# A grouped-query attention stage: dividing the probabilities before they are transposed instead of dividing the output

## The edit

The probabilities are multiplied by the inverse of their row sums on ScalarE, in place, before they are transposed. For each unit VectorE inverts the sums (`invert`) and ScalarE then multiplies (`normalise`); the transposes wait for that. The probabilities have three buffers instead of two. The spreading of the sums on TensorE, its copy on ScalarE and the multiplication of the output on VectorE are gone. ScalarE now copies the high part of the output from PSUM, and the subtraction that gives the low part moves from GpSimd to VectorE.

```diff
@@ -1652,11 +1652,9 @@
 def unit_slots(pairs, loops):
 
 
-    early = {1: [("RB", -1)], 7: [("RB", 0)]}
     late = {5: [("WO", -1, 0)], 6: [("WO", -1, 1)], 10: [("WO", 0, 0)], 11: [("WO", 0, 1)]}
     product = {0: (-1, 0, 1), 1: (-1, 1, 3), 2: (-1, 3, 5), 3: (-1, 5, 8), 5: (0, 0, 1), 6: (0, 1, 2), 7: (0, 2, 4)}
     leave = {4: -1, 8: 0}
-    recip = {0: -1, 5: 0}
     prepare = [(0, 0), (0, 1), (0, 2), (0, 3), (0, 4), (0, 7), (0, 8), (0, 9), (1, 1), (1, 2), (1, 3), (1, 4), (1, 7), (1, 9)]
     work = [("PROJ", t) for t in range(NT)] + [("QT", r) for r in range(6)]
     slots = []
...
@@ -1692,6 +1688,7 @@
     NQ = 6
     p = unit_plan(2 * L)
     T_BANK_, O_BANK_, W_BANK_ = 4, 6, 7
+    RING_ = 3
     slots = unit_slots(2 * L, L)
     weights_at, output_weights_at = 13, 9
 
...
@@ -1699,11 +1696,10 @@
     WH, WL = A.take("WH", [P, wcols], F32R), A.take("WL", [P, wcols], F32R)
     rawo = A.take("rawo", [P, 2, D])
     WOH, WOL = A.take("WOH", [P, 2, 2, D], F32R), A.take("WOL", [P, 2, 2, D], F32R)
-    probs = A.take("probs", [P, 2, 2 * HALF])
+    probs = A.take("probs", [P, RING_, 2 * HALF])
     negmax = A.take("negmax", [P, 2, 2])
-    rsum, rinv = A.take("rsum", [P, 4, 2, 4]), A.take("rinv", [P, 4, 2, 4])
+    rsum, rinv = A.take("rsum", [P, 4, 2]), A.take("rinv", [P, 4, 2])
     OH, OL = A.take("OH", [P, 2, HALF], F32R), A.take("OL", [P, 2, HALF], F32R)
-    OF, RB = A.take("OF", [P, 2, HALF]), A.take("Rb", [P, HALF])
     QH, QL = A.take("QH", [P, 3, T], F32R), A.take("QL", [P, 3, T], F32R)
     CH, CL = A.take("CH", [P, 3, HALF], F32R), A.take("CL", [P, 3, HALF], F32R)
     KH, KL = A.take("KH", [P, 2, T], F32R), A.take("KL", [P, 2, T], F32R)
...
@@ -1730,18 +1726,16 @@
     def probs_view(u):
         n = (p.tile[u] + 1) * P
         if p.short[u]:
-            return probs[:, u % 2, :].rearrange("p (h k) -> p h k", h=2)[:, :, 0:n]
-        return probs[:, u % 2, 0:n].rearrange("p (h k) -> p h k", h=2)
+            return probs[:, u % RING_, :].rearrange("p (h k) -> p h k", h=2)[:, :, 0:n]
+        return probs[:, u % RING_, 0:n].rearrange("p (h k) -> p h k", h=2)
 
     def probs_block(u, h, k):
         at = (h * HALF if p.short[u] else 0) + k * P
-        return probs[:, u % 2, at:at + P]
+        return probs[:, u % RING_, at:at + P]
 
     def bank_wait(pe, ev):
 
-        if ev[0] == "RB":
-            pe.wait_ge(s.rbc, ev[1] + 1)
-        elif ev[0] == "WO":
+        if ev[0] == "WO":
             pe.wait_ge(s.acc, 2 * ev[1] + ev[2] + 1)
         elif ev[0] == "PROJ":
             pe.wait_ge(s.mul, 3 * (ev[1] * NT + ev[2] + 1))
...
@@ -1814,11 +1808,6 @@
                 rope(0, t)
             weights_low(1)
             for w in slots:
-                if w.leave is not None:
-                    g = w.leave
-                    pool.wait_ge(s.oh, g + 1)
-                    nc.gpsimd.tensor_tensor(OL[:, g % 2, :], OF[:, g % 2, :], OH[:, g % 2, :].bitcast(F32),
-                                            ALU.subtract).then_inc(s.ol, 1)
                 for ev in w.late:
                     if ev[0] == "PROJ":
                         rope(ev[1], ev[2])
...
@@ -1844,12 +1833,7 @@
                 nc.scalar.activation(WOH[:, i % 2, :, :], rawo[:, :, :], ACT.Copy).then_inc(s.woh, 1)
 
             def late(ev):
-                if ev[0] == "RB":
-                    act.wait_ge(s.rb, ev[1] + 1)
-                    if ev[1] > 0:
-                        act.wait_ge(s.om, ev[1])
-                    nc.scalar.activation(RB[:, :], c.PS[:, W_BANK_, :], ACT.Copy).then_inc(s.rbc, 1)
-                elif ev[0] == "PROJ":
+                if ev[0] == "PROJ":
                     _, i, n = ev
                     act.wait_ge(s.tm, i * NT + n + 1)
                     if i >= 3 and n == 0:
...
@@ -1876,19 +1860,25 @@
 
             def exps(u):
                 act.wait_ge(s.max, u + 1)
-                if u >= 2:
-                    act.wait_ge(s.tr, p.part_end[u - 2])
-                g, tq = p.quad[u], p.tile[u] % 4
-                if g >= 4 and u % UNITS in (0, 4):
-                    act.wait_ge(s.recip, g - 3)
+                if u >= RING_:
+                    act.wait_ge(s.tr, p.part_end[u - RING_])
+                if u >= 4:
+                    act.wait_ge(s.recip, u - 3)
                 if p.short[u]:
                     for h in range(2):
                         nc.scalar.activation(probs_view(u)[:, h, :], score_view(u)[:, h, :], ACT.Exp,
                                              bias=negmax[:, u % 2, h:h + 1],
-                                             accum_out=rsum[:, g % 4, h, tq:tq + 1]).then_inc(s.exp, 1)
+                                             accum_out=rsum[:, u % 4, h:h + 1]).then_inc(s.exp, 1)
                 else:
                     nc.scalar.activation(probs_view(u), score_view(u), ACT.Exp, bias=negmax[:, u % 2, 0:1],
-                                         accum_out=rsum[:, g % 4, p.head[u], tq:tq + 1]).then_inc(s.exp, 1)
+                                         accum_out=rsum[:, u % 4, 0:1]).then_inc(s.exp, 1)
+
+            def normalise(u):
+
+                act.wait_ge(s.recip, u + 1)
+                for h in range(2 if p.short[u] else 1):
+                    v = probs_view(u)[:, h, :] if p.short[u] else probs[:, u % RING_, 0:(p.tile[u] + 1) * P]
+                    nc.scalar.activation(v, v, ACT.Copy, scale=rinv[:, u % 4, h:h + 1]).then_inc(s.norm, 1)
 
             ln_scalar(act, nc, c, s)
             weights_high(0)
...
@@ -1900,21 +1890,22 @@
                 late(("QT", 0, r))
             weights_high(1)
             exps(0)
+            normalise(0)
             for w in slots:
-                for ev in w.early:
-                    late(ev)
+                if w.leave is not None:
+                    g = w.leave
+                    act.wait_ge(s.pv, g + 1)
+                    if g >= 2:
+                        act.wait_ge(s.wo, 2 * (g - 1))
+                    nc.scalar.activation(OH[:, g % 2, :], c.PS[:, O_BANK_, :], ACT.Copy).then_inc(s.oh, 1)
                 for v in w.exps:
                     exps(v)
                 if w.u is not None:
                     for m in range(p.part_end[w.u - 1] if w.u else 0, p.part_end[w.u]):
                         if m % 2 == 0:
                             turned(m)
-                if w.leave is not None:
-                    g = w.leave
-                    act.wait_ge(s.om, g + 1)
-                    if g >= 2:
-                        act.wait_ge(s.wo, 2 * (g - 1))
-                    nc.scalar.activation(OH[:, g % 2, :], OF[:, g % 2, :], ACT.Copy).then_inc(s.oh, 1)
+                for v in w.exps:
+                    normalise(v)
                 for ev in w.late:
                     late(ev)
                 if w.u is not None:
...
@@ -1986,28 +1977,30 @@
                 late(("PROJ", 0, t))
             for r in range(NQ):
                 late(("QT", 0, r))
+            def invert(u):
+                dve.wait_ge(s.exp, p.exp_end[u])
+                if u >= 4:
+                    dve.wait_ge(s.norm, p.exp_end[u - 4])
+                h = 2 if p.short[u] else 1
+                nc.vector.reciprocal(rinv[:, u % 4, 0:h], rsum[:, u % 4, 0:h]).then_inc(s.recip, 1)
+
             largest(0)
             largest(1)
+            invert(0)
             for w in slots:
-                if w.leave is not None:
-                    g = w.leave
-                    dve.wait_ge(s.pv, g + 1)
-                    dve.wait_ge(s.rbc, g + 1)
-                    if g >= 2:
-                        dve.wait_ge(s.ol, g - 1)
-                    nc.vector.tensor_tensor(OF[:, g % 2, :], c.PS[:, O_BANK_, :], RB[:, :], ALU.mult).then_inc(s.om, 1)
                 if w.u is not None:
                     for m in range(p.part_end[w.u - 1] if w.u else 0, p.part_end[w.u]):
                         if m % 2 == 1:
                             turned(m)
+                if w.leave is not None:
+                    g = w.leave
+                    dve.wait_ge(s.oh, g + 1)
+                    nc.vector.tensor_tensor(OL[:, g % 2, :], c.PS[:, O_BANK_, :], OH[:, g % 2, :].bitcast(F32),
+                                            ALU.subtract).then_inc(s.ol, 1)
+                for v in w.exps:
+                    invert(v)
                 for v in w.scores:
                     largest(v)
-                if w.recip is not None:
-                    g = w.recip
-                    dve.wait_ge(s.exp, p.exp_end[UNITS * (g // 2) + (UNITS - 1 if g % 2 else 3)])
-                    if g >= 4:
-                        dve.wait_ge(s.rb, g - 3)
-                    nc.vector.reciprocal(rinv[:, g % 4, :, :], rsum[:, g % 4, :, :]).then_inc(s.recip, 1)
                 for ev in w.late:
                     late(ev)
 
...
@@ -2054,7 +2047,7 @@
             def turn(u):
                 for m in range(p.part_end[u - 1] if u else 0, p.part_end[u]):
                     _, h0, h1, k0, k1 = p.parts[m]
```

(22 more changed lines are left out.)

## The program it belongs to

```python
def _L1_attn_ref(x, Wq, Wkv, Wo):
    HQ, HK, DH = (32, 8, 64)
    ...
    q = q * cos + _rotate_half(q) * sin
    k = k * cos + _rotate_half(k) * sin
    scores = jnp.einsum('bhqd,bhkd->bhqk', q, k) * scale
    causal = jnp.triu(jnp.ones((T, T), bool), 1)
    scores = jnp.where(causal, -jnp.inf, scores)
    attn = jax.nn.softmax(scores.astype(jnp.float32), axis=-1).astype(x.dtype)
    out = jnp.einsum('bhqk,bhkd->bhqd', attn, v)
    out = out.transpose(0, 2, 1, 3).reshape(B, T, HQ * DH)
    return out @ Wo
```

## Where the time went without the edit

| What | Value |
| --- | --- |
| Time, median of 3 runs | 2590.24 us (2590.11 to 2594.38) |
| Profiled execution: its own time, its span | 2588.67 us, 2586.5 us |
| TensorE matmul busy (PE) | 2394.8 us (93%) |
| VectorE busy (DVE) | 1670.0 us (65%) |
| ScalarE busy (ACT) | 1270.9 us (49%) |
| GpSimd busy (POOL) | 498.5 us (19%) |

### Its profile

The page is one execution under the profiler, slowest core; times in us unless marked ns, Lnnn a source line. Parts: engine busy times, 40 slices in busy tenths (PEclk is TensorE's granted clock), DMA queues, the critical chain, the costliest instruction groups (busy, mean ns, idle before and its releaser), DMA issues. The chain is left out here.

```text
span 2586.5 us, 45678 instructions
## 1 busy us (share of the span) xinstructions
PE 2394.8 (93%) x16428; PEld 1923.7 (74%) x16428; DVE 1670.0 (65%) x3254; ACT 1270.9 (49%) x2618; POOL 498.5 (19%) x623
## 2 busy tenths in 40 slices
PE   6999999999999889999999998799997888899799
PEld 5988889888898776666666665588886667666587
DVE  6666665666666676656666565676675447677667
ACT  3554544545444436556655565343435223577543
POOL 3022010220111023212222110122212212321021
PEclk9999999999999899999999999899998878999899
DMA  2000000000000111001000000111101010011011
GB/s 64 17 4 16 20 4 16 4 16 20 4 0 1 39 33 33 22 24 28 20 20 22 17 17 1 38 48 49 43 31 25 15 44 15 21 25 36 21 44 42
DMA packets 37872, 61.96 MB, mean 24 GB/s; under 512 B 9280, under 2 KB 19600, under 8 KB 36560
## 3 DMA queue, kind: packets, MB, share of 16 engines
q1 hardware_dynamic: 37728, 60.03, 8.1%
HBM read 45.99 MB, written 1.05 MB: 18 GB/s over the span
## 5 line engine op out<-in xcount | busy, mean ns | idle before, releaser
L377 DVE TENSOR_REDUCE negmax<-PS 128x1 f32<-128x1024 f32 x128 | 156.8, 1225 | 193.0 <-PE PS L273 193.0
L357 ACT ACTIVATE PTH<-PS 128x512 fp32r<-128x512 f32 x256 | 139.2, 596 | 250.7 <-PE PS L290 250.7
L163 PE MATMUL PS<-XTH,WH 128*128 128x512 f32 x624 | 254.1, 407 | 7.9 <-POOL DL L902 4.0
L163 PE MATMUL PS<-XTL,WH 128*128 128x512 f32 x624 | 248.8, 399 | 0.0
L163 PE MATMUL PS<-XTH,WL 128*128 128x512 f32 x624 | 248.8, 399 | 0.0
L1981 DVE COPY PT<-PS 128x512 f32<-128x512 f32 (+3 forms) x176 | 93.9, 534 | 217.7 <-PE PS L2061 216.7
L1039 DVE SCALAR_TENSOR_TENSOR X<-PS,G,X 128x256 f32<-128x256 f32 x448 | 185.2, 476 | 3.6 <-PE PS L163 3.6
L934 ACT ACTIVATE HH<-HF 128x512 fp32r<-128x512 f32 x124 | 78.4, 632 | 196.0 <-DVE HF L1023 182.0
L389 DVE TENSOR_TENSOR PTL<-PS,PTH 128x512 fp32r<-128x512 f32 x256 | 163.9, 682 | 11.9 <-ACT PTH L357 11.9
L2061 PE MATMUL PS<-ident,probs 128*128 128x128 f32 x1152 | 158.7, 274 | 1.8 <-ACT PT L1873 1.8
L304 PE MATMUL PS<-PTH,VH 128*128 128x256 f32 x512 | 150.9, 295 | 1.9 <-DVE X L420 1.9
(11 more groups left out here) (319 smaller groups left out, 6871.8 us busy)
## 6 DMA issues: line engine op xcount, KB each, us to landing
raw<-f_wgu SPq DMA_DIRECT2D x54, 256.0 KB, 2.6
raw<-a_w SPq DMA_DIRECT2D x8, 1024.0 KB, 4.8
rawd<-f_wd SPq DMA_DIRECT2D x54, 128.0 KB, 2.5
rawo<-a_wo SPq DMA_DIRECT2D x16, 256.0 KB, 2.6
CH<-QH SPq DMA_DIRECT2D x32, 128.0 KB, 2.3
CL<-QL SPq DMA_DIRECT2D x32, 128.0 KB, 2.3
raw<-a_w SPq DMA_DIRECT2D x8, 384.0 KB, 3.0
WE<-f_w SPq DMA_DIRECT2D x1, 3072.0 KB, 12.9
```

The source lines that it names most:

```text
L163: mm = nc.tensor.matmul(out, a[la], b[rb], start=start and n == 0, stop=stop and n == len(parts) - 1)
L357: nc.scalar.activation(p.pt(p.units[n], j, nb), c.PS[:, T_BANK + m % 2, 0:nb * P] .rearrange("p (b q) -> p b q", q=P), ACT.Copy).then_inc( ...
L377: nc.vector.tensor_reduce(c.negmax[:, n % RING:n % RING + 1], unit_scores(c, p, n), AX.X, ALU.max, negate=True).then_inc(s.max, 1)
```

## Forecast, written ahead of the run

TensorE was taken to bound the attention, busy 601.76 of 631 us. Removing spreadings saves 3 us per pair, new waits of 2 to 4 us repay it: likely +0.1 per pair, +2 in all, 2592 us, range 2562 to 2624.

## On the chip

About level: a run takes 0.22% less time than it did.

The kernel with the change takes 2585.68 us (median of 20 runs, 2581.19 to 2588.02) against 2591.53 us before (20 runs), a ratio of 0.9978 with a 95% interval of 0.9971 to 0.9985: faster by 5.9 us. The profiled executions, 2585.19 and 2588.67 us, lie 3.5 us apart.

The account below looks back on a forecast made before the run.

Parts of the forecast that it names:

- +1.5: Changed attention: upper end of the predicted net change per pair, -1 to +1.5 us, likely +0.1.
- What the spreadings were worth: TensorE's path: two spreadings of sums removed per pair, about 1.5 us each, 3 us per pair, 48 us in all.
- What the second pass costs ScalarE: ScalarE passes over all probabilities again: 11.8 us more per pair, giving 33.7 us against TensorE's about 35.4.
- What is given back: TensorE waits 2 to 4 us per pair for late multiplications and the serial loop, paying back the 3 us almost entirely.
- the sign: Whole kernel: likely +2 us, slightly slower; chances 0.36 for faster, 0.22 for no change, 0.42 for slower.
- the value picked: TensorE's waits per pair at the likeliest net: 3 us of removed spreadings paid back, plus 0.1 us.
- the forecast change of +2 us: Whole kernel: likely net of +0.1 us per pair, +2 us in all, for 2592 us.
- Where it is given back: TensorE waits in the last long units and where ScalarE also evicts queries and keys; pairs with projections lose less.
- The serial loop of exponential, inversion and maximum: ScalarE and VectorE: inversion (0.20 us) before the next maximum (1.015 us) makes one loop of some 2.5 us per long unit.

## Afterwards

### Why the prediction was wrong

The prediction was 2592 us, a hair slower; the kernel became 5.9 us faster. The range, 2562 to 2624 us, held the time, but its ends do not all follow from the terms: waits of 2 to 4 us per pair less 3 us of removed work give -1 to +1 us and not +1.5, and -1 us in each of sixteen pairs is 2574 us and not 2562.

**Main cause of the outcome.** The change removes 46 us of TensorE work, with the waits ahead of it, from the path and gives 40 of it back in new hand-offs between the engines. With the spreading of the sums on TensorE and ScalarE's copies of it alone left out, the kernel took 2545.98 us, 46.1 us less than before. Each further part of the change then costs: the output's path over ScalarE and VectorE with the third buffer 6.2 us (2552.16), the inversion of every unit's sums 3.8 us (2555.91, within the intervals), the multiplication on ScalarE 29.8 us (2585.68). Per loop of two pairs, the distance at which the same matmul comes back: 80.93 us, minus 6.03, plus 1.25, plus 0.52, plus 3.33, is 80.00. Eight such loops give 48, 10, 4 and 27 us, within some 4 us of the times; the rest lies at the start and the end of the attention. The sizes hold for this order of adding: a gap between two units that the output's path had lengthened from 2.84 to 3.42 us is back at 2.87 us with the multiplication, while its neighbours grow.

**What the spreadings were worth: right.** I took 1.5 us for each from its duration and the wait ahead of it, 48 us in all. Removing them alone measured 46.1 us, putting them back beside the change as work that nothing uses 45.6 us. An item of the bounding engine, with its wait, was worth its whole price.

**What the second pass costs ScalarE: right.** I took 11.8 us per pair from the exponentials and expected 33.7 us of ScalarE per pair. The trace after has 191.6 us of multiplication in sixteen pairs, 12.0 each, and ScalarE is busy for 65.24 of 80 us, 32.6 per pair.

**What is given back: mis-sized, and this turned the sign.** I expected TensorE to wait 2 to 4 us per pair for the late multiplication and for the loop of exponential, inversion and maximum, and put the likeliest at the price of the spreadings plus 0.1 us, about 3.1. Multiplication and inversions together measured (80.00 - 76.15) / 2 = 1.93 us per pair in the loop, and 33.5 us or 2.1 per pair in the kernels' times (2585.68 against 2552.16): the low end of the expected waits, and 1.0 to 1.2 us below the value picked. The output's path, which the sum had put at nothing, cost 0.63 us per pair in the loop and 0.4 in the times, so some 2.5 us came back in all. These two errors of opposite sign partly cancelled, so that the time lies this near to the forecast is partly luck. What is left of them, about half a microsecond in each of sixteen pairs, is the 8 us between the forecast change of +2 us and the measured -5.9.

**Where it is given back: right for the greater part.** Waits were expected for the last long units, and fewer in the pairs with projections. Of the 5.1 us per loop that the change takes above the removal alone, 3.7 lie around the transposes of the last four long units of the two pairs, and 1.2 around those of the second long unit of each. That evictions of queries and keys add to it was expected too and not tried apart. The pair in whose slots the next projections are made loses 2.1 us against the removal alone, the other 3.0.

**The serial loop of exponential, inversion and maximum: wrong.** I expected the inversion, standing ahead of the next maximum, to hold the exponentials. They had waited 37.2 us (long units) and 31.8 us (short ones) for the maxima over the attention before; with the change, 0.2 us. The chain of waits was already there, and ScalarE's multiplication fills the time in which it used to wait. Without the multiplication the inversions do hold the exponentials, but little: these wait 69.6 and 39.0 us for the maxima with inversions, 62.4 and 36.3 us without, and the kernel takes 3.8 us more. In the change it is the multiplication that waits for the inversion (63.4 us), and TensorE's transposes for the multiplication (27.1 us). From the waits of the kernel after over 979 to 1610 us (L1881 is the multiplication, L1985 the inversion, L2054 the transposes, L1873 the exponentials of the long units, L1964 their maxima; us in all, times, longest):

```profile
ACT probs L1881 <- DVE rinv L1985: 63.4, 113, 1.9
...
PE PS L2054 <- ACT probs L1881: 27.1, 50, 1.9
...
ACT probs L1873 <- DVE negmax L1964: 0.2, 1, 0.2
```

**What holds the multiplication: its start and its length.** With half of the columns multiplied the kernel took 2566.45 us, with a constant factor and no inversions 2569.12 us: each gives back more than half of the 29.8 us, so neither the length nor the late start accounts for the cost alone. How much is due to the inversion's place alone stays open, since the constant also shortened each multiplication by some 0.09 us.

**Missed altogether: the output's path.** I counted ScalarE's new read of the output and the subtraction on VectorE as nothing. VectorE loses one 0.68 us operation and gains another, but at another place. The multiplication of the output ran ahead of VectorE's copy of transposed tiles, in time that it would mostly have spent waiting for them; the subtraction stands behind that copy, right ahead of a maximum that the exponential waits for. At the place looked at in the traces the exponential then waited 2.05 us for its maximum instead of 0.93. With the third buffer that made 1.25 us per loop; the two were not run apart.

### What to carry to other kernels

Work removed from the bounding engine is worth its duration and the wait ahead of it, as long as nothing else moves; measure the removal alone, even with the arithmetic missing, and the price of the replacement shows as the rest. Here the replacement brought a second engine to four fifths of the loop's time (65 of 80 us), and with in-order queues and one unit of lead that cost 30 us, though the first engine stayed the busier one: look for stretches in which the second engine needs longer per unit than the first. An operation that moves to another engine at equal cost must be checked for what stands right behind it in the new queue.

### What the runs showed of the hardware

A multiplication on ScalarE whose factor comes from a tile took 1150 ns at 1024 columns and 394 ns at 128, with a constant 1067 and 301 ns: 83 and 93 ns more, and 81 to 98 ns over all eight widths. The Trainium skill, in "ScalarE: Activation LUTs", under "What ACT_TABLE_LOAD costs", says that each pointer operand of one value per partition adds about 93 ns to an ACTIVATE; the trace agrees.

In the last pair, where no projections are left, TensorE waits 0.77, 1.90 and 0.75 us for multiplications, and after the 1.90 us its granted clock falls from 1.00 to 0.50, until 1608 us; a matmul of the output projection then takes 0.41 us instead of 0.28. Stretches of the kernel after (the stretch, its length, busy time and count on PE, PEld, DVE, ACT and POOL, then the granted clock):

```profile
1590.00:1600.00 10.00, 8.23 (x63) 5.26 (x60) 6.38 (x12) 8.74 (x14) 0.00 (x0) 1.00 0.00 1
1600.00:1605.00 5.00, 2.87 (x14) 2.58 (x14) 2.73 (x6) 4.16 (x6) 0.00 (x0) 0.68 0.00 0
1605.00:1610.00 5.00, 4.98 (x22) 3.68 (x24) 1.38 (x2) 0.60 (x1) 0.00 (x0) 0.63 0.02 5
1610.00:1615.00 5.00, 4.22 (x26) 1.54 (x22) 0.10 (x1) 0.60 (x1) 0.00 (x0) 1.00 0.00 0
```

The means of 0.68 and 0.63 mix the two levels, 2.4 and 1.2 GHz. In the kernel before, the clock stays at 1.00 up to 1620 us. Multiplications are not needed for the fall: with them and the inversions left out, the clock at the end of the attention fell to 0.50 as well, after TensorE had waited 2.29 us for a copy on ScalarE. So a wait on a bounding TensorE can be paid twice, though in the changed kernel's attention only once, at the end.
